# An earlier load of A12 on SyncE, and a new order of VectorE's work and TensorE's T4 products near the end

### What does this kernel compute?

```python
x = x + einsum('bsi,boi->bso', x, weight[adapter_ids])      # x (8,512,2048), one 2048x2048 weight per batch
mask = arange(2048)[None, :] < length[:, None]
y = einsum('bet,bt->be', x, mask) / length                  # masked row means
yc = conv1d(y, conv_w, K=5, padding 2)                      # along the 512 rows
return x + x * sigmoid(yc)[:, :, None]
```

### Which lines change?

Three things: SyncE issues the first half of A12 directly behind A11, and GpSimd's queue no longer carries it; VectorE reads product 7 of pair 1 out of its accumulator two `lo` parts earlier; VectorE rather than ScalarE rounds the T4 sums. In the same stretch TensorE runs all of `sum_last_product` after the second unit of pair 0's second half of rows, not half of it after the first and half after the second.

```diff
@@ sync @@
             load_x(A11, 0)
             load_x(A11, 1)
+            load_x(A12, 0)
             sp.wait_ge(first_loaded[3], 16)
@@ gpsimd @@
             for half in range(2):
                 gather(1, "B11", half)
-            for half in range(2):
-                load_x(A12, half)
-                gather(0, "B21", half)
+            gather(0, "B21", 0)
+            load_x(A12, 1)
+            gather(0, "B21", 1)
@@ scalar @@
             scale(1)
-            act.wait_ge(t4_summed, PAIRS * KT)
-            nc.scalar.copy(t4_parts[:, :, 0, :], t4_sums[:, :, :]).then_inc(t4_rounded, 1)
             act.wait_ge(t4_sum_ready, 1)
@@ vector @@
             sum_t4(0, 5)
+            sum_u3(1, 0)
+            sum_u3(1, 1)
+            take_off_e7(1)
             lo_w(1, 4, 1)
             sum_t4(0, 6)
             lo_w(1, 4, 2)
-            sum_u3(1, 0)
-            sum_u3(1, 1)
-            take_off_e7(1)
+            sum_t4(0, 7)
             lo_w(1, 4, 3)
-            sum_t4(0, 7)
             for k in range(KT):
                 sum_t4(1, k)
+            dve.wait_ge(t4_summed, PAIRS * KT)
+            nc.vector.tensor_copy(t4_parts[:, :, 0, :], t4_sums[:, :, :]).then_inc(t4_rounded, 1)
             dve.wait_ge(t4_rounded, 1)
@@ tensor @@
             for v in range(UNITS):
                 tile_unit(0, 1, v)
-                if v < 2:
-                    sum_last_product(range(v * KT // 2, (v + 1) * KT // 2))
+                if v == 1:
+                    sum_last_product(range(KT))
                 elif v == 2:
                     convolve(1)
```

### What did one profiled run look like?

How to read it: one execution, slowest core, us unless ns; L and a number is a source line. 1 busy time by engine, 2 the same in 40 slices (tenths; PEclk the granted TensorE clock), 3 DMA queues, 4 the chain that set the end, 5 groups by cost and what they waited for, 6 DMA issues and landing times.

```text
span 174.9 us, 2421 instructions; the slowest of 8 cores (172.4 to 174.9 us)
## 1 busy us (share of the span) xinstructions
PE 166.0 (95%) x724; PEld 134.9 (77%) x724; DVE 134.8 (77%) x198; ACT 86.5 (49%) x93; POOL 52.8 (30%) x51
## 2 busy tenths in 40 slices
PE   4979999999999999999999999999999999998990
PEld 3737888888888887888888888888888888687870
DVE  1028687776798788999999998875999999993331
ACT  3138373646356451688964686342439944000510
POOL 5888885152302330443515463500000000000000
PEclk9999999999999999999999999999999999999998
DMA  3799999999999999999999999999999452400096
GB/s 10 265 281 302 304 311 304 339 319 325 260 210 217 212 240 307 304 313 229 216 212 212 216 212 219 217 212 216 210 214 210 94 240 73 163 0 4 2 298 186
DMA packets 6685, 37.91 MB, mean 217 GB/s; under 512 B 1040, under 2 KB 1040, under 8 KB 2960
## 3 DMA queue, kind: packets, MB, share of 16 engines
q0 software_dynamic: 5232, 32.51, 74.8%
q1 hardware_dynamic: 1440, 5.24, 9.4%
HBM read 33.56 MB, written 4.19 MB: 216 GB/s over the span
## 4 chain that ended last, share of the span: by engine, by line
PE 74%; DVE 8%; issue 7%; DMA 6%; ACT 2%; DVEq 1%; ACTq 0%
PE psum L887 72%; DMA wblk<-weight,half_at 4%; DVE junk L666 3%; DVE junk L657 2%; DVE xs L601 1%; DMA adapter_i<-adapter 1%; PE psum L960 1%; ACT xs L435 1%; PE psum L930 1%; DVE ring_lo L601 1%; DVE x L688 0%; ACT ring_hi L468 0%; PE psum L941 0%; DVEq L633 0%; DVEq L245 0%
## 5 line engine op out<-in xcount | busy, mean ns | idle before, releaser
L887 PE MATMUL psum<-ring_hi,xs 128*128 128x512 f32 x400 | 99.4, 389 | 0.0
L887 PEld LDWEIGHTS psum<-ring_hi,xs 128*128 128x128 f32 x400 | 75.0, 188 | 15.6
L435 ACT CAST ring_hi<-wblk 128x1024 fp32r<-128x1024 f32 x50 | 51.4, 1051 | 49.4 <-PE psum L887 21.2
L601 DVE TENSOR_TENSOR ring_lo<-wblk,ring_hi 128x1024 fp32r<-128x1024 f32 x51 | 61.4, 1222 | 11.8 <-ACT ring_hi L435 8.6
L348 POOL DMA_INDIRECT wblk<-weight,piece_at x26 | 40.6, 1560 | 57.9 <-DVE ring_lo L601 40.6
L887 PE MATMUL psum<-ring_lo,xs 128*128 128x512 f32 x204 | 55.2, 390 | 0.1
L887 PEld LDWEIGHTS psum<-ring_lo,xs 128*128 128x128 f32 x204 | 38.1, 188 | 8.6 <-issue 0.8
L611 DVE TENSOR_TENSOR xs<-xs,xs 128x1024 fp32r<-128x1024 f32 x14 | 16.7, 1220 | 5.6 <-ACT xs L426 5.6
L426 ACT CAST xs<-xs 128x1024 fp32r<-128x1024 f32 x14 | 14.6, 1048 | 6.8 <-DMA xs<-x 4.8
L887 PE MATMUL psum<-xs 128*128 128x512 f32 x60 | 15.0, 396 | 0.4 <-DVE x L625 0.4
L887 PEld LDWEIGHTS psum<-xs 128*128 128x128 f32 x60 | 11.0, 188 | 2.9 <-issue 0.8
(11 more groups left out here) (64 smaller groups left out, 66.4 us busy)
## 6 DMA issues: line engine op xcount, KB each, us to landing
xs<-x POOLq DMA_DIRECT2D x6, 512.0 KB, 19.6
out<-x SPq DMA_DIRECT2D x2, 1024.0 KB
xs<-x SPq DMA_DIRECT2D x2, 512.0 KB, 6.7
out<-xs SPq DMA_DIRECT2D x1, 1008.0 KB
out<-x SPq DMA_DIRECT2D x2, 256.0 KB
out<-x SPq DMA_DIRECT2D x1, 512.0 KB
wblk<-weight,piece_at POOLq DMA_INDIRECT x26, 25.6
wblk<-weight,unit_at POOLq DMA_INDIRECT x3, 7.5
```

Of the source, the lines that this page charges most:

```text
L435: nc.scalar.copy(hi_at(n, r, v), w_unit(n, OPERAND[r], v)).then_inc(hi_ready, 1)
L601: nc.vector.tensor_tensor(lo_at(n, r, v), w_unit(n, OPERAND[r], v), hi_at(n, r, v).bitcast(F32), ALU.subtract).then_inc(lo_ready, 1)
L887: mm = nc.tensor.matmul(psum[:, acc, h, :], xs[AREA[r][x_part]][:, rows], w[:, j * ROWS:(j + 1) * ROWS], start=first and j == 0, stop=last ...
```

### How fast was the old version?

| | |
|---|---|
| median of 3 runs | 176.04 us (175.08 to 180.14) |
| the profiled execution's own time | 176.42 us |
| its span, slowest core (all cores 172.4 to 174.9) | 174.9 us |
| TensorE busy | 166.0 us (95%) |
| VectorE busy | 134.8 us (77%) |
| ScalarE busy | 86.5 us (49%) |
| DMA | 37.91 MB, mean 217 GB/s |

### What was expected?

The prediction took TensorE to bound the kernel, from the landing of the first weights on. 176.04 us - 1.0 us (two waits near the end) + 0.7 us (later first weights) = 175.7 us, range 174.5 to 177.1 us.

### Did it help?

The kernel now needs 1.8% more time.

The changed kernel takes 178.64 us, the median of 5 runs (177.46 to 180.13), against 175.49 us for the kernel before (5 runs, 174.99 to 180.14). The ratio is 1.0182, 95% interval [1.0124, 1.024]: slower by about 1.8%, outside the predicted range and on the other side of no change. Medians in this document are over all runs; ratios leave out the runs in which the cores of one die were longer at a lower clock than those of the other.

What follows compares the result with a forecast made beforehand.

Steps and rivals of the forecast that it cites:

- 1.0 us won at the end: Near the end of TensorE's work: two idle waits, 0.42 us and 0.59 us, go, together 1.0 us.
- 0.7 us lost at the start: At the start: 0.52 MB more joins the transfers, so the first weights land an estimated 0.7 us later.
- the 0.42 us wait of pair 1: Last product: TensorE's 0.42 us idle, held by VectorE's subtraction of product 7, goes once that is done two low parts earlier.
- the split of the T4 sums: Ahead of the T4 products: ready near 158.1 us, some 0.6 us before TensorE asks, ending a 0.59 us wait.
- not needing ScalarE for the rounding: Ahead of the T4 products: VectorE needs no hop to ScalarE, helping the split come early; no separate size given.
- the first weights would land 0.7 us later: First weights' gather, 7.43 us: the extra load partly fills gaps and partly runs behind them, landing them 0.7 us later.
- the half block: Early load at the start: 0.52 MB, worth 1.7 us at 300 GB/s; paid in full, the time is 176.8 us.
- a delay of the first weights moves the whole kernel: TensorE's chain from its first products: matmuls run without a break from 14.73 us, so delayed first weights move everything.

### Why was the prediction wrong?

It forecast 175.7 us from 1.0 us won at the end and 0.7 us lost at the start; measured were 178.64 us against 175.49 us.

**The main cause: two losses, the larger at the end, where TensorE's clock fell to half behind a short wait followed by the T4 products.** In the changed kernel four of eight cores ran the matmuls behind the sixteen small products at a granted clock of 0.50, twelve of them in 5.02 us where a core that kept its clock took 3.01 us; from the small products to the last unit group the slowest core needed 9.85 us and one that kept its clock 6.69 us, a loss of 3.2 us. The time is that of the slowest core. Without the early load the rest of the change still cost 0.56% (ratio 1.0056), and its profile shows the same fall on two cores. With the early load and the block of sixteen products but VectorE's old order and no wait, no core of the profiled run fell at the end (ratio 1.0028; in one of its ten runs one core had a mean clock as low as 0.981). With the block alone, and no wait, none did in ten runs (0.9981). With the whole change but the products in two halves of eight, the first half behind the same short wait, none did in the profiled run either. So the short wait lowered the clock only together with the block of sixteen; a longer one, of 1.49 us, did it ahead of eight products too. The early load alone cost 0.5% (1.0052).

- **That reading product 7 two low parts earlier would take away the 0.42 us wait of pair 1.** The wait did go: thirty matmuls ran in 6.96 us without a stop. But the reads had moved ahead of two low parts and one sum of 0.74 us, not, as forecast, of as much in sums as in low parts. And the 0.42 us was not a fixed price: with the block alone, and with the early load alone, VectorE's order unchanged in both, no core of the profiled runs had this wait.
- **That the split of the T4 sums would come some 0.6 us before TensorE asks for it.** This step failed, and the rest of the end hung on it. The prediction took VectorE's work as the same and its end as the same. But the reads of product 7 wait until TensorE has finished it; put ahead of low parts and a sum that could have run meanwhile, they left VectorE standing for 1.06 us on core 5, and everything behind them, the split too, came later against TensorE: at 159.18 us, with TensorE free at 159.19 us and the products starting at 159.33 us. In the old order the split was 1 us early, with the block alone as with load and block.
- **That VectorE would gain by not needing ScalarE for the rounding.** The hop was worth nothing. From the end of the last T4 sum (157.44 + 0.08 = 157.52 us) to the end of the split (157.91 + 0.18 = 158.09 us) it had been 0.57 us by way of ScalarE; in the changed kernel it is 159.18 - 158.62 = 0.56 us.
- **That the first weights would land 0.7 us later.** Too small for the landing. Over the eight cores the first products began at 10.67 to 12.67 us before (median 11.6) and at 12.37 to 13.81 us after (median 13.3): 1.7 us, all that the half block is worth at 300 GB/s, and not the 0.7 us of a load that partly fills gaps. On core 5, which had been the latest, it was 0.81 us. That the load alone raised the time by only about 0.9 us, near the 0.7 us of the sum, is luck as far as the working goes, and why it was not the full 1.7 us is not shown. The slowest core, which sets the time, may have started late before; and in the profile of the load alone the first products came 1.7 us later but the T4 products only 0.5 us (median 158.0 against 157.5 us), as the wait ahead of pair 1, up to 1.14 us before, was gone and the wait for the split was 0.35 us instead of 0.49 to 0.59 us. The prediction, which said that a delay of the first weights moves the whole kernel, added this loss and the waits won back as if they were independent. The Trainium skill, "DMA: Bandwidth & Descriptors", section "Queues, rings and completion order", says that each DMA engine takes turns between the queues that have work. The trace fits this: A12 stands on SyncE's queue behind A11, the weights on GpSimd's, and the weights' DMA on core 5 grew from 7.43 to 8.19 us; no row here shows the turns themselves.
- **The term that was missing: the clock.** The prediction priced every matmul at one clock, and so put at nothing the 3.2 us that the slowest core lost. The Trainium skill, "TensorE: Matmul & The Clock Gate", section "What's actually happening", tells of a gate that gives the array 1.2 or 2.4 GHz by how busy it has been. The trace agrees on the two levels (0.50 and 1.00 of 2.4 GHz).

Some things stay open. The load alone and all but the load cost 0.5% and 0.6%; together they cost 1.8% with wide intervals. One reason stands in the profiles: with the rest of the change in place no wait near the end was left to shrink, and the load moved the first products by 1.8 us (median 11.5 to 13.3 us) and the T4 products by 1.7 us (157.2 to 158.9 us), nearly all of it. That is one profile each, and no run separates it from chance. And cores 6 and 7 of the changed kernel kept their clock and still had spans of 175.6 and 175.8 us: SyncE's last wait for the stores was 4.2 and 4.1 us there, against 2.1 us on the other six. The kernel with the block alone had 4.2 us on two cores too, so neither the load nor VectorE's new order is needed for it; why was not tried. VectorE's new order alone was not run either.

### What carries over to other kernels?

Moving work earlier on an engine is free only if what it waits for is there by then: look up when its input is finished, and count what stands behind it in the queue. Where TensorE has a stretch of tiny matmuls, make sure that no wait stands ahead of it, and read the granted clock of every core there; on 8 cores one that falls sets the time. A transfer that nobody needs yet is not free at the start, when the first operands are on their way, even if it goes by another queue. And where waits further on can shrink, neither a delay at the start nor a wait taken away need change the time by its full length.

### What did the runs show of the hardware?

- TensorE's clock fell while it was busy: on core 5 of the changed kernel 0.50 over 164 to 168 us with 4.00 of 4.00 us busy, after a gap of 0.14 us and 1.92 us of sixteen 4-column products. All eight cores had this gap and these products, and four fell. With the same products and no gap (1.84 us) it held on all eight cores in both profiles, with the gap and eight products (1.02 us) on all eight in one. A wait of 1.49 us ahead of eight products (1.02 us) lowered it on two of eight cores, one of 0.34 to 0.36 us and one of 0.49 to 0.59 us on none.
- Which cores fall differs from run to run: in the ten runs of everything but the load, one to five of the eight cores had a mean clock under 0.985.
- At the start of the run with the load alone, waits of 2.01 and 2.55 us ahead of the first products left two of eight cores at half the clock, 3.60 and 3.62 us for eight products; a wait of 2.61 us on another core of the same run did not (2.08 us).
